# Half tiles of two layers contracted as pairs of 64-row matmuls, with another order of slot kinds

**Profiler page.** One profiled execution on the slowest core, in us unless ns is written; L12 is line 12 of the kernel. 1 busy time (PEld: TensorE's weight loads), 2 busy tenths in 40 slices (PEclk: granted clock), 3 DMA queues, 4 the chain that ended last, 5 costly groups with the idle time before them and its releaser, 6 DMA issues.

```text
span 2613.6 us, 32227 instructions
## 1 busy us (share of the span) xinstructions
PE 2446.3 (94%) x8112; PEld 1498.9 (57%) x8112; DVE 2256.6 (86%) x2478; ACT 1755.5 (67%) x2402; POOL 1970.6 (75%) x1206
## 2 busy tenths in 40 slices
PE   0599999999999999999999999999999999999999
PEld 0365565656556565655656565565656556566643
DVE  0499989989888998989899998989999898999961
ACT  1477777767767776777677676767767676776731
POOL 6678788787878878787887877788787778855630
PEclk9899999999999999999999999999999999999999
DMA  2644453444445344444544443444445344444400
GB/s 61 164 114 123 113 139 108 129 111 130 107 112 138 106 127 115 126 111 119 132 112 124 112 135 101 120 131 113 124 112 136 100 122 129 113 122 115 123 34 1
DMA packets 195438, 298.23 MB, mean 114 GB/s; under 512 B 41342, under 2 KB 55934, under 8 KB 195196
## 3 DMA queue, kind: packets, MB, share of 16 engines
q1 hardware_dynamic: 175364, 292.16, 40.2%
q0 software_dynamic: 19968, 5.15, 2.4%
q10 hardware_dynamic: 8, 0.01, 0.0%
HBM read 287.33 MB, written 9.84 MB: 114 GB/s over the span
## 4 chain that ended last, share of the span: by engine, by line
POOL 50%; issue 22%; DVE 12%; PE 7%; ACT 5%; SPq 2%; DMA 1%; DVEq 0%; POOLq 0%; ACTq 0%
POOL p_lo L433 33%; POOL emb L422 17%; DVE prod L702 7%; PE acc L828 4%; ACT p_hi L538 3%; DVE prod L682 2%; ACT hid L508 2%; DVE d_lo L713 2%; PE acc L883 1%; DVE stage L708 1%; SPq L355 1%; DMA x_copy<-x_scratch 1%; PE hid L874 1%; PE hid L872 1%; SPq L338 1%
## 5 line engine op out<-in xcount | busy, mean ns | idle before, releaser
L433 POOL TENSOR_TENSOR p_lo<-prod,p_hi 128x1024 fp32r<-128x1024 f32 x576 | 1372.7, 2389 | 392.4 <-ACT p_hi L538 386.6
L702 DVE TENSOR_TENSOR prod<-hid,x_copy 128x1024 f32<-128x1024 f32 x1024 | 1227.3, 1214 | 120.2 <-POOL p_lo L433 65.2
L828 PE MATMUL acc<-prod,w_sb 128*128 128x512 f32 (+1 forms) x2688 | 1230.8, 594 | 0.1
L538 ACT ACTIVATE p_hi<-prod 128x1024 fp32r<-128x1024 f32 x576 | 608.2, 1056 | 266.0 <-DVE prod L702 261.0
L828 PEld LDWEIGHTS acc<-prod,w_sb 128*128 128x128 f32 (+1 forms) x2688 | 505.5, 190 | 465.7 <-issue 428.0
L508 ACT ACTIVATE hid<-acc,b_sb 32x512 f32<-32x512 f32 x1024 | 659.7, 644 | 136.9 <-DVE prod L702 112.0
L422 POOL DMA_INDIRECT emb<-tbl_in,ids_tile x624 | 597.1, 957 | 155.0 <-issue 129.1
L828 PE MATMUL acc<-p_hi,w_hi 128*128 128x512 f32 x1152 | 554.7, 481 | 0.8 <-ACT p_hi L538 0.8
L546 ACT ACTIVATE d_hi<-stage 128x512 fp32r<-128x512 f32 x512 | 305.6, 597 | 292.5 <-DVE stage L708 284.6
L828 PE MATMUL acc<-p_hi,w_lo 128*128 128x512 f32 x1152 | 451.5, 392 | 0.0
L828 PE MATMUL acc<-p_lo,w_hi 128*128 128x512 f32 x1152 | 367.9, 400 | 69.2 <-POOL p_lo L433 67.9
(11 more groups left out here) (34 smaller groups left out, 705.0 us busy)
## 6 DMA issues: line engine op xcount, KB each, us to landing
x_copy<-x_scratch SPq DMA_DIRECT2D x1280, 128.0 KB, 3.0
x_shift<-x_scratch SPq DMA_DIRECT2D x448, 234.0 KB
emb<-tbl_in,ids_tile POOLq DMA_INDIRECT x624
x_scratch<-x_t SPq DMA_DIRECT2D x64, 78.0 KB
x_scratch<-x_t SPq DMA_DIRECT2D x64, 40.0 KB
z_scratch<-z SPq DMA_DIRECT2D x32, 64.0 KB
x_copy<-w_split_in SPq DMA_DIRECT2D x1, 1664.0 KB
x_copy<-z_scratch SPq DMA_DIRECT2D x2, 768.0 KB, 5.4
```

The source lines that it names most:

```text
L433: nc.gpsimd.tensor_tensor(p_lo[:, at, :, :], prod[:, pos, :, :], p_hi[:, at, :, :].bitcast(F32), ALU.subtract).then_inc(lo_ready, 1)
L538: nc.scalar.activation(p_hi[:, index % P_RING, :, :], prod[:, pos, :, :], ACT.Copy).then_inc(hi_ready, 1)
L702: nc.vector.tensor_tensor(prod[:, slot, :, :], left.unsqueeze(1).to_broadcast([P, PAIR, COLS]), x_copy[:, r % XC, pair * PAIR:(pair + 1) * ...
L828: return nc.tensor.matmul(bank, w, rhs, start=first, stop=last)
```

**Old kernel.**

- time, median of 3 (lowest to highest): 2614.64 us (2614.57 to 2616.45)
- profiled execution: its own time, the span: 2613.6 us, 32227 instructions
- TensorE matmuls busy: 2446.3 us, 94%
- TensorE weight loads busy: 1498.9 us, 57%
- VectorE busy: 2256.6 us, 86%
- ScalarE busy: 1755.5 us, 67%
- GpSimd busy: 1970.6 us, 75%

**Task.**

```python
Wr = Ws[i].reshape(F0, Fk, S)                  # F0 = 39, Fk = 39, 64, 64, S = 128
out = relu(einsum('bfd,bgd,fgs->bsd', x, h, Wr) + bs[i][None, :, None])
h, direct = out[:, :64], out[:, 64:]           # the last layer: all of out is direct
...
z = sum(concatenate(outs, axis=1), axis=-1)
h = maximum(concatenate([z, dense_ctx], 1) @ W_top1 + b_top1, 0)
y = maximum(h @ W_top2 + b_top2, 0) @ W_top3
```

**Modification.** Of 40 fields 39 are real, so half a tile's rows of each layer are padding. The change lays the last fields out anew, so that a layer has 19 full tiles and one of 64 rows. The half tile of layer 1 lies in partitions 0 to 63, that of layer 2 in 64 to 127, and they are contracted together, pass by pass, into two banks: layer 1 of a block with layer 2 of the block before. VectorE, ScalarE and GpSimd still work on pairs of full height. The weights are loaded by more, smaller DMAs at the start, one more copy DMA runs in each block, and the order of the slot kinds changes; their numbers in each layer do not.

```diff
-KINDS = ("F" * -(-K0 // PAIR), "PNDPDPPNPN", "PNDPDPPNNN")
+KINDS = ("F" * -(-K0 // PAIR), "DNPPDPPNNP", "PNDPDNPPNN")
 SLOTS = tuple(len(k) for k in KINDS)
-WHOLE_W = [(layer, i) for layer in (1, 2) for i in range(SLOTS[layer]) if KINDS[layer][i] == "N"]
-SPLIT_W = [(layer, i) for layer in (1, 2) for i in range(SLOTS[layer]) if KINDS[layer][i] != "N"]
+
+
+GROUPS_AT = (((0, 0, 0, 1), (1, 1, 1, 0)), ((1, 0, 1, 0), (0, 1, 0, 1)))
+LAST_QUARTERS = (0, 1, 2, 2)
+HALF_QUARTERS = ((0, 1, 2, 2), (0, 1, 0, 1))
+HALF = P // 2
+HALF_X = KF
+SLOT_AT = (tuple((g, pair) for g in range(NG) for pair in range(SG)),
+           ((0, SG - 1), *((0, pair) for pair in range(SG - 1)), *((1, pair) for pair in range(SG))))
+HALF_SLOT = (SLOTS[1] - 1, 0)
+HALF_AFTER = 0
+assert KINDS[1][-1] == KINDS[2][0] == "P" and KINDS[2][HALF_AFTER] != "D"
...
+def weight_pieces(at):
+
+    pieces = []
+    for q in range(FQ):
+        for e, (layer, i) in enumerate(at):
+            g, pair = SLOT_AT[layer - 1][i]
+            part = GROUPS_AT[layer - 1][g][q]
+            quarters = HALF_QUARTERS[layer - 1] if i == HALF_SLOT[layer - 1] else LAST_QUARTERS
+            if pair == SG - 1 and quarters[q] != q:
+                pieces.append([q, e, 1, 0, 1, q, part])
+                pieces.append([q, e, 1, 1, 2, quarters[q], part])
+            elif pieces and pieces[-1][0] == q and pieces[-1][3:] == [0, PAIR, q, part] and sum(pieces[-1][1:3]) == e:
+                pieces[-1][2] += 1
+            else:
+                pieces.append([q, e, 1, 0, PAIR, q, part])
+    return pieces
...
-            sp.dma_start(w_staged, w_split).then_inc(w_loaded, 16)
-            sp.dma_start(w_sb[:, :, :, :].rearrange("p a b c -> p (a b c)"), w_whole).then_inc(w_loaded, 16)
+            for at, to, given in ((SPLIT_AT, w_staged.rearrange("p (a b c) -> p a b c", b=PAIR, c=LAYER), w_split),
+                                  (WHOLE_AT, w_sb[:, :, :, :], w_whole)):
+                by_group = given.rearrange("p (a g b c) -> p a g b c", g=NG, b=PAIR, c=LAYER)
+                for q, e, n, k0, k1, rows, part in weight_pieces(at):
+                    sp.dma_start(to[q * GB:(q + 1) * GB, e:e + n, k0:k1, :],
+                                 by_group[rows * GB:(rows + 1) * GB, e:e + n, part, k0:k1, :]).then_inc(w_loaded, 16)
...
-                        src = bass.AP(tensor=x_scratch, offset=((r % SCR) * XROWS + i * PAIR * FQ + q) * COLS,
-                                      ap=[[0, GB], [FQ * COLS, PAIR], [1, COLS]])
+                        first = i * PAIR * FQ + q
+                        second = (KF - 1) * FQ + LAST_QUARTERS[q] if i == SG - 1 else first + FQ
+                        src = bass.AP(tensor=x_scratch, offset=((r % SCR) * XROWS + first) * COLS,
+                                      ap=[[0, GB], [(second - first) * COLS, PAIR], [1, COLS]])
                         sp.dma_start(x_copy[q * GB:(q + 1) * GB, r % XC, i * PAIR:(i + 1) * PAIR, :],
                                      src).then_inc(copy_loaded[i], 16)
+
+                src = bass.AP(tensor=x_scratch, offset=((r % SCR) * XROWS + (KF - 1) * FQ) * COLS,
+                              ap=[[COLS, FQ // 2], [0, GB], [1, COLS]])
+                sp.dma_start(x_copy[HALF:P, r % XC, HALF_X, :], src).then_inc(copy_loaded[SG - 1], 16)
...
+            nc.gpsimd.memset(x_copy[0:HALF, :, HALF_X, :], 0.0).then_inc(half_cleared, 1)
...
-                for q in range(FQ):
+                for q, part in enumerate(GROUPS_AT[layer][g]):
                     last = nc.scalar.activation(
                         hid[layer][q * GB:(q + 1) * GB, g, :],
-                        acc[g * GB:(g + 1) * GB, group_index(layer, r) % 2, :], ACT.Relu,
-                        bias=b_sb[g * GB:(g + 1) * GB, layer:layer + 1])
+                        acc[part * GB:(part + 1) * GB, group_index(layer, r) % 2, :], ACT.Relu,
+                        bias=b_sb[part * GB:(part + 1) * GB, layer:layer + 1])
...
+                        second = HALF_X if layer == 2 and i == HALF_SLOT[1] else pair * PAIR + 1
                         nc.vector.tensor_tensor(
                             prod[:, slot, :, :], left.unsqueeze(1).to_broadcast([P, PAIR, COLS]),
-                            x_copy[:, r % XC, pair * PAIR:(pair + 1) * PAIR, :], ALU.mult).then_inc(prod_ready, 1)
+                            x_copy[:, r % XC, pair * PAIR:second + 1:second - pair * PAIR, :],
+                            ALU.mult).then_inc(prod_ready, 1)
...
+            def contract_halves(m, r, with_first, with_second):
+
+
+                halves = []
+                if with_first:
+                    halves.append((1, m, r, slice(0, HALF), True))
+                if with_second:
+                    halves.append((2, m - 1, r - 1, slice(HALF, P), False))
+                for a in range(3):
+                    for layer, mb, rb, rows, ends in halves:
+                        i = HALF_SLOT[layer - 1]
+                        e = SPLIT_AT.index((layer, i))
+                        at = slots_before("P", layer, rb, i) % P_RING
+                        w = (w_hi, w_lo, w_hi)[a][rows, e, PAIR - 1, :]
+                        rhs = (p_hi, p_hi, p_lo)[a][rows, at, PAIR - 1, :]
+                        half = nc.tensor.matmul(acc[:, group_index(layer, rb) % 2, :], w, rhs, start=False,
+                                                stop=ends and a == 2)
+                        if a == 2:
+                            half.then_inc(split_used, 1)
...
+                        half = i == HALF_SLOT[layer - 1]
+                        tiles = PAIR - 1 if half else PAIR
                         pe.wait_ge(hi_ready, slots_before("P", layer, m, i + 1))
-                        for k in range(PAIR):
+                        for k in range(tiles):
                             product(w_hi[:, e, k, :], p_hi[:, at, k, :], start and k == 0)
                             product(w_lo[:, e, k, :], p_hi[:, at, k, :])
                         pe.wait_ge(lo_ready, slots_before("P", layer, m, i + 1))
-                        for k in range(PAIR):
+                        for k in range(tiles):
                             last = product(w_hi[:, e, k, :], p_lo[:, at, k, :], False, stop and k == PAIR - 1)
-                        last.then_inc(split_used, 1)
+                        if half and layer == 1 and r == 0:
+                            contract_halves(m, r, True, False)
+                        elif not half:
+                            last.then_inc(split_used, 1)
...
+                    if layer == 2 and i == HALF_AFTER:
+                        contract_halves(m + 1, r + 1, r < BLOCKS - 1, True)
```

More of the change, by code:

```diff
@@ L56 @@
 SG = KF // PAIR
-KINDS = ("F" * -(-K0 // PAIR), "PNDPDPPNPN", "PNDPDPPNNN")
+KINDS = ("F" * -(-K0 // PAIR), "DNPPDPPNNP", "PNDPDNPPNN")
 SLOTS = tuple(len(k) for k in KINDS)
-WHOLE_W = [(layer, i) for layer in (1, 2) for i in range(SLOTS[layer]) if KINDS[layer][i] == "N"]
-SPLIT_W = [(layer, i) for layer in (1, 2) for i in range(SLOTS[layer]) if KINDS[layer][i] != "N"]
+GROUPS_AT = (((0, 0, 0, 1), (1, 1, 1, 0)), ((1, 0, 1, 0), (0, 1, 0, 1)))
[8 more added lines that the diff above has]
+assert KINDS[1][-1] == KINDS[2][0] == "P" and KINDS[2][HALF_AFTER] != "D"
+WHOLE_AT = [(layer, i) for layer in (1, 2) for i in range(SLOTS[layer]) if KINDS[layer][i] == "N"]
+SPLIT_AT = [(layer, i) for layer in (1, 2) for i in range(SLOTS[layer]) if KINDS[layer][i] != "N"]
+WHOLE_W, SPLIT_W = ([(layer, g * SG + SLOT_AT[layer - 1][i][1]) for layer, i in at for g in range(NG)]
+                    for at in (WHOLE_AT, SPLIT_AT))
+def weight_pieces(at):
[13 more added lines that the diff above has]
+    return pieces
+WEIGHT_LOADS = 3 + len(weight_pieces(WHOLE_AT)) + len(weight_pieces(SPLIT_AT))
 N_RING = 4
@@ L165, in build @@
         x_shift = sb("x_shift", [P, K0, COLS])
-        x_copy = sb("x_copy", [P, XC, KF, COLS])
+        x_copy = sb("x_copy", [P, XC, KF + 1, COLS])
         prod = sb("prod", [P, SLOTS[0] + N_RING + RAW_RING, PAIR, COLS])
@@ L172, in build @@
         w0_sb = sb("w0_sb", [ROWS0, K0, LAYER])
[L173 to L177, removed]
+        w_sb = sb("w_sb", [P, len(WHOLE_AT), PAIR, LAYER])
+        w_hi = sb("w_hi", [P, len(SPLIT_AT), PAIR, LAYER], F32R)
+        w_lo = sb("w_lo", [P, len(SPLIT_AT), PAIR, LAYER], F32R)
+        w_staged = x_copy[:, 1, :, :].rearrange("p k c -> p (k c)")[:, 0:len(SPLIT_AT) * PAIR * LAYER]
         b_sb = sb("b_sb", [P, 3])
@@ L223, in build @@
         copy_loaded = [sem(f"copy_loaded{i}") for i in range(SG)]
+        half_cleared = sem("half_cleared")
         first_ready = sem("first_ready")
@@ L348, in load_copies @@
                     if r >= XC:
-                        wait_multiplied(sp, 2, m - XC, SLOTS[2] - SG + i)
+                        last_use = max(s for s in range(SLOTS[2]) if SLOT_AT[1][s][1] == i)
+                        wait_multiplied(sp, 2, m - XC, last_use)
                     for q in range(FQ):
```

(43 more changed lines are left out.)

**After the run.** The edit cost 1.0% of the run time.

| | time, median | lowest to highest | ratio to before, 95% interval |
|---|---|---|---|
| before | 2615.55 us | 2614.57 to 2618.82 | |
| after the change | 2643.18 us | 2641.32 to 2644.24 | 1.0103 [1.0089, 1.0117] |

The kernel is 27.6 us slower. The span of the profiled execution is 2642.4 us.

A forecast was written before the change was run, and what follows sets the result against it. The prediction took TensorE to bound the loop over blocks, only just. Of 0.69 us saved there per block (44 us in all), 0.4 us would be kept, 26 us over 64 blocks: about 2590 us, range 2560 to 2632 us.

The forecast's parts named there:

- TensorE bounds this kernel: Loop over blocks: TensorE sets the time, but only just, busy for 385.45 us of 400 against VectorE's 368.17.
- step from 0.69 us saved on TensorE to 0.4 us kept in a block: Each block: TensorE saves 0.69 us, part goes back to waits, 0.4 us is kept, 26 us over 64 blocks.
- The price of the pair: TensorE, half tiles: six 64-row matmuls cost 0.69 us a block in place of 1.38 us for two full-height tiles.
- Side by side: TensorE, half tiles: if each pair of 64-row matmuls runs at once in the array's halves, the six cost 0.69 us.
- The new order lets GpSimd catch up: Block border: one more slot between split slots lets GpSimd catch up after its gathers; no separate size given.
- The weight loads at the start cost nothing: Kernel start: the additional weight loads lie under some 50 us of gathers and cost nothing.
- The case named for the other side: TensorE: six matmuls run serially, saving nothing; drains of 0.2 us per change add 26 us: 2640 us; slower had chance 0.22.

**Why the prediction was wrong.**

The forecast was 2590 us, faster, by a shorter time on TensorE; 2643.18 us were measured, slower than before and above the range.

- **The main cause of the 27.6 us is a wait for a copy.** The change adds one small copy of x to each block and counts it in the semaphore of the last pair of copies. VectorE's staged tiles of layer 1 (kind D) do not read it, but wait for it: VectorE idled 62.2 us for x copies ahead of its staged tiles, and 1.5 us before. With the copy counted in a semaphore of its own the kernel took 2620.14 us, 23.0 us less. (The wait cost less than its 62.2 us, since it had stood in part in the place of a wait for low parts, which was 28.6 us with it and 60.0 without.) The new order of the slots plays into it, because it asks for the last pair of copies earlier: with the copy and its shared semaphore alone, in the old order, the kernel took 2617.76 us, and with the new order alone 2616.68 us, both beside 2616.09 us for the kernel before. The prediction priced the additional weight loads but did not mention this copy, and so put it at nothing without a reason. That is the step that turned its sign.
- **"TensorE bounds this kernel" was wrong.** It rested on a busy share of 385 us in 400. It was tested in the changed kernel with the copy in a semaphore of its own. With the six half-height matmuls left out, TensorE's busy time fell by 56.2 us, the idle time ahead of the matmuls of the low parts grew from 72.2 us to 127.6, and the kernel took 2617.88 us, a ratio of 1.0010 to the kernel before where it was 1.0016 with them. With them at full height instead, it was 1.0016 again. In the kernel before, no run took work off TensorE, but its page had said the same: the chain of waits that ended last gave TensorE 7% and GpSimd 50%. And by the starts of the matmuls TensorE needs 42 x 0.43 us for its fp32 matmuls, 78 x 0.227 us for the split ones and 0.44 us for the transposes, 36.2 us in a block, where a block takes 38.0 us on the average from transposes to transposes. So about 1.8 us in each block were already waits. The prediction's step from 0.69 us saved on TensorE to 0.4 us kept in a block fails here: next to nothing is kept. Without it the forecast would have been a time near that of before.
- **The price of the pair was too low.** Side by side was right: the two matmuls of a step start within some 10 ns of each other. But three steps were priced at 0.69 us. Around them about 0.4 us come on top, in four delays of about 0.1 us each: into the 64-row form, between the first and the second step, out of the form, and at the first fp32 matmul behind it. So the pair costs 1.08 us and saves about 0.27 us in a block, not 0.69 us. The delays into the form and out of it fit the Trainium skill, TensorEngine Tiling (Array Packing), section "Key Properties": a change of tiling mode drains the engine, and separate tiles run in parallel. The delay between the first and the second step falls where both halves are already in 64-row form; what it is, no run here shows.
- **"The new order lets GpSimd catch up" came true in part, and without gain.** With the order alone VectorE's idle time ahead of its products fell from 120.2 to 61.9 us, but only 5.5 us of that were waits for GpSimd's low parts. Nearly all the rest were 13 long waits whose releaser the profile does not show; during nearly all of them GpSimd was issuing gathers. VectorE's idle time ahead of the low parts of kind D rose from 47.2 to 106.5 us, and the time was the same.
- **"The weight loads at the start cost nothing" held.** They end at 22.7 us instead of 14.1 us, and TensorE's first transposes, which wait for the first gathers, start at 58.5 us in both.
- **The case named for the other side came near the time (2640 us) by luck.** It had the six matmuls running one after another, which they did not, and the array draining at each change, on the path. Delays of about that size are there, 0.4 us in a block, but TensorE does not set the pace, and 23.0 of the 27.6 us came from VectorE's wait.

Left open: the 4 us (ratio 1.0016) that remain when the copy has its own semaphore. The copy alone, in the old order, measured 1.7 us, inside its interval. Another candidate is the clock granted to TensorE, which no run varied by itself: its mean was 0.988 to 0.995 in every execution with the new layout, and 0.995 to 0.997 in every one without it. Between 150 us and the end of the loop over blocks, the trace of the kernel before has one stretch of 3.4 us at the lower of the two levels, 1.2 GHz, and the trace with the separate semaphore has nine. A block with such a stretch is mostly about 0.5 us longer than the same block with the new order alone, but the block behind it is often as much shorter, so the cost need not add up. Nor was it shown by a run which engine does set the pace. VectorE is busy for 35.0 us of a block's 38.0 and hangs on ScalarE's roundings and GpSimd's low parts for much of the rest; that is read from the traces.

**What to carry to other kernels.**

A busy share of 96% did not make TensorE the bottleneck here, where its matmuls overlap and their ends are modelled in the profile: sum the spacings of its starts, and see how much of the chain of waits is its own. A semaphore that counts a bundle of transfers makes every reader wait for the last of them; a transfer added to the bundle should be counted apart when only a later reader needs it. And two changes that cost nothing one by one (a reader moved earlier, a transfer landing later) can meet; here that follows from the traces and from one run with each alone, not from a run with just the two.

**What the runs showed of the hardware.**

- Two 64-row matmuls in different halves of the array start mostly 3 to 10 ns apart, even when three of the one half are issued before three of the other. Alternating them in the program made no difference: from the 128-row matmul before the six to the one behind them it was 1.24 us with one half issued first and 1.22 us with the two alternating.
- A switch between 128-row and 64-row matmuls costs about 0.1 us on each side (0.32 us from start to start instead of 0.23), the step from the first pair of 64-row matmuls to the second another 0.1 us (0.33 us), and so does the first fp32 matmul behind them (0.53 us to the next start instead of 0.43). For a single tile of three split matmuls this eats more than half of what pairing gives.
- A copy of 128 KB landed 6.08 us after its issue at the end of 21 such copies in a row, where the median over all of them is 3.0 us. That the copies ahead of it in the queues are the reason was not tried.
